# Matrix products of a graph network: resident and streamed slices interleaved, node sums, norms and the dense tail in two parts

### What does this kernel compute?

```python
x = _layernorm(x + _L0_gnn_ref(x, L0_gnn_weight, src, dst, edge_type_16))   # per-relation weights, summed over edges
x = _layernorm(x + _L1_gnn_ref(x, edge_index, 3125, W, b))                  # mean over incoming edges, then a dense layer
x = _layernorm(x + _L2_gnn_ref(x, edge_index, edge_weight))                 # one weighted sum over edges
x = _layernorm(x + _L3_gnn_ref(x, edge_index, edge_weight, fc_w, b, a))     # scattering features, dense layer, PReLU
```

### What does the change do?

**Order of slices.** Resident are now groups 4, 5 and 6; streamed are 0, 1, 2, 3, 7 and the last. Slices, no longer groups, take turns: in five cycles of eight, streamed and resident slices stand as S S R S R S S R (`SEQ`), and then come the five slices of the last group. Streamed groups alternate between PSUM banks 0 and 1, resident ones use bank 6. Each resident slice has its own semaphore. SyncE issues the first product's loads as: five resident, two streamed, five resident, three streamed, five resident, then the other streamed ones.

**Two parts.** Chunks 0 to 15 and 16 to 24 are parts. The first sums by nodes stand ahead of position 33 of `SEQ` (`FIRST_AT`), and each part has its own copy, norm and semaphore count. A product starts when part one of its input is there, and waits for part two at its sixth slice (position 5). Results go straight to `u1` to `u4`, `x2`, `x3` in `kept`; `cur` and ScalarE's copy of it go. In the mean layer the first sums by nodes move one group earlier.

**Tail.** `feats` and the transposed features lie in resident slots that are free by then. VectorE makes the first pair during product 5, and part one of the second pair after the first sums by nodes. Eleven of the 14 transposed units are issued inside product 5, ahead of positions 18, 20, ..., 30, 38, 39, 40 and 42. The dense matmuls come bank by bank behind it, and bias, PReLU, norm and store run for each part.

**Loops.** TensorE's products are written out five times; ScalarE's loop covers k = 2 to 4 and SyncE's k = 2 to 5.

```diff
+S_GROUPS = [0, 1, 2, 3, 7]
+R_GROUPS = [4, 5, 6]
+for cycle in range(len(S_GROUPS)):
+    own_s, own_r = S_SLICES[5 * cycle:5 * cycle + 5], R_SLICES[3 * cycle:3 * cycle + 3]
+    SEQ += [own_s[0], own_s[1], own_r[0], own_s[2], own_r[1], own_s[3], own_s[4], own_r[2]]
+SEQ += [(GROUPS - 1, cg) for cg in range(CG)]
+DONE = sorted(range(GROUPS), key=lambda g: POS[g, CG - 1])
+PARTS = [(0, FIRST), (FIRST, CH)]
+FIRST_AT = 33
...
@@ sync
+            def load(k, n):
+                g, cg = STREAM[n]
+                sp.wait_ge(slice_used, SLICES * k + CG + POS[STREAM[n - CG]] + 1 if n >= CG else SLICES * (k - 1) + CG + SLICES - CG + n + 1)
...
-            sp.wait_ge(own_put, 2)
-            load_product(1, True)
+            sp.wait_ge(x_ready, 1)
+            keep(0)
+            load(1, 0)
+            load(1, 1)
+            keep(1)
+            for n in range(2, CG):
+                load(1, n)
+            sp.wait_ge(own_put, 2)
+            keep(2)
+            for n in range(CG, len(STREAM)):
+                load(1, n)
...
@@ vector
-            for k in range(2, KP):
-                v.wait_ge(slice_used, CG * GROUPS * (k + 1) + CG)
-                v.wait_ge(cur_kept, k - 1)
-                v.tensor_copy(cur[:, 0:FIRST, :], node_sums[:, 0:FIRST, :])
-                v.wait_ge(node_put, k + 1)
-                v.tensor_copy(cur[:, FIRST:, :], node_sums[:, FIRST:, :]).then_inc(x_ready, 1)
+            for k, u in ((2, u1), (3, u2), (4, u3)):
+                for i, (a, b) in enumerate(PARTS):
+                    v.wait_ge(node_put, 2 * k + 1 + i)
+                    v.tensor_copy(u[:, a:b, :], node_sums[:, a:b, :]).then_inc(cur_ready, 1)
...
+            v.wait_ge(slice_used, last_used + POS[R_GROUPS[0], CG - 1] + 1)
+            pair(0, 0, CH, ((u1, u2), (u3, u2)))
+            v.wait_ge(slice_used, last_used + POS[R_GROUPS[1], CG - 1] + 1)
+            for i, (a, b) in enumerate(PARTS):
+                v.wait_ge(node_put, 11 + i)
+                v.tensor_copy(u4[:, a:b, :], node_sums[:, a:b, :]).then_inc(cur_ready, 1)
+                v.wait_ge(cur_ready, 11 + i)
+                pair(1, a, b, ((u2, u4), (u4, u3)))
...
@@ tensor
+            def product(k, x, between):
+                pe.wait_ge(cur_ready, 2 * k - 1)
+                for i, (g, cg) in enumerate(SEQ):
+                    if i == POS[S_GROUPS[0], FIRST // CI]:
+                        pe.wait_ge(cur_ready, 2 * k)
+                    if i == FIRST_AT:
+                        pe.wait_ge(product_copied, GROUPS * k + FIRST_GROUPS)
+                        by_nodes(ident2[:, :], 0)
+                    between(i)
...
+                    for ci in range(CI):
+                        c = cg * CI + ci
+                        o = ps[F * (c % 2):F * (c % 2) + F, BANK[g], 0:blocks * BLK].rearrange("p (b d) -> p b d", d=BLK)
+                        last = pe.matmul(o, x[:, c, :], m[:, :, ci, :], start=(c < 2), stop=(c >= CH - 2))
+                    last.then_inc(slice_used, 1)
+                pe.wait_ge(product_copied, GROUPS * k + GROUPS)
+                by_nodes(ident2[:, :], 1)
...
+            product(KP - 1, u3, turns)
+            pe.wait_ge(cur_ready, 11)
+            pe.wait_ge(ft_copied, 11)
+            fc_sums(0)
+            pe.wait_ge(feats_ready, 6)
+            for u in range(11, 14):
+                turn(u)
+            fc_sums(1)
+            pe.wait_ge(ft_copied, 14)
+            fc_sums(2)
+            fc_sums(3)
```

More of the change, by code:

```diff
@@ L511, in _ @@
             sp.sem_inc(slice_used, CG)
[L513 to L520, removed]
             for n, (g, cg) in enumerate(FIRST_ORDER):
@@ L527, in _, with keep @@
                     sp.dma_start(ring[:, n % CG, :], counts_t[0][g, cg]).then_inc(landed[n % CG], 16)
-            def keep(g):
+            def keep(r):
                 for cg in range(CG):
[L531 to L539, removed]
+                    sp.dma_start(resident[:, CG * (RES - 1 - r) + cg, :], weights_t[0][R_GROUPS[r], cg]).then_inc(resident_landed[r][cg], 16)
@@ L725, in _, with group_out @@
             put_out(NF - 1, (NF - 1) % 2, q, q2)
[L727 to L735, removed]
+            def group_out(k, g):
+                width = LASTB * BLK if g == GROUPS - 1 else GN
+                act.wait_ge(slice_used, SLICES * k + CG + POS[g, CG - 1] + 1)
+                act.copy(y_t[:, g * GN:g * GN + width], ps[:, BANK[g], 0:width]).then_inc(product_copied, 1)
             def norm(n, squares):
@@ L1149, in _, with means_add @@
             v.wait_ge(x_ready, 1)
-            for p in range(GROUPS):
+            def means_add(p):
                 width = LASTB * BLK if p == GROUPS - 1 else GN
@@ new lines, in pair @@
+            def pair(j, a, b, places):
+                before = 2 * (j + (a > 0))
+                for i, (one, other) in enumerate(places):
+                    v.tensor_tensor(feats[j][:, a:b, i, :], one[:, a:b, :], other[:, a:b, :], ALU.subtract).then_inc(diff_ready, 1)
+                for i in range(2):
+                    v.wait_ge(diff_ready, before + i + 1)
+                    v.scalar_tensor_tensor(out=feats[j][:, a:b, i, :], in0=feats[j][:, a:b, i, :], scalar=-1.0, in1=feats[j][:, a:b, i, :],
+                                           op0=ALU.mult, op1=ALU.max).then_inc(feats_ready, 1)
@@ new lines, in _, with turn @@
+            for k in range(1, KP - 1):
+                product(k, kept[:, k - 1, :, :], lambda i: None)
+            def turn(u):
+                j, q = u // 7, u % 7
+                if turn_bank(u) == 7 and u:
+                    pe.wait_ge(ft_copied, u)
+                for c in range(4 * q, min(4 * q + 4, CH)):
+                    last = pe.transpose(ps[:, turn_bank(u), P * (c % 4):P * (c % 4) + P], feats[j][:, c, :, :].rearrange(FLAT), ident[:, :])
+                last.then_inc(ft_put, 1)
@@ new lines, in turns, with fc_sums @@
+            def turns(i):
+                for u, at in TURN_AT.items():
+                    if at == i:
+                        pe.wait_ge(feats_ready, 2 if u < 7 else 4)
+                        turn(u)
+            product(KP - 1, u3, turns)
+            def fc_sums(bank):
+                chunks = range(8 * bank, min(8 * bank + 8, CH))
+                for j in range(3):
+                    for c in chunks:
+                        x = (ft0[:, P * c:P * c + P], y_t[:, c * PC:c * PC + P], ft1[:, P * c:P * c + P])[j]
+                        last = pe.matmul(ps[:, FC_BANKS[bank], F * (c % 8):F * (c % 8) + F], x, fc_t[:, (1, 0, 2)[j], :],
+                                         start=(j == 0 and c % 8 == 0), stop=(j == 2), skip_group_check=True)
+                last.then_inc(fc_put, 1)
```

276 lines of the change are left out of this document (151 added, 125 removed).

### What did one profiled run look like?

The page is one execution under the profiler, slowest core; times in us unless marked ns, Lnnn a source line. Parts: engine busy times, 40 slices in busy tenths (PEclk is TensorE's granted clock), DMA queues, the critical chain, the costliest instruction groups (busy, mean ns, idle before and its releaser), DMA issues.

```text
span 1622.4 us, 27166 instructions
## 1 busy us (share of the span) xinstructions
PE 1267.0 (78%) x7594; PEld 914.9 (56%) x7595; DVE 856.9 (53%) x3124; ACT 786.7 (48%) x1595; POOL 800.0 (49%) x842
## 2 busy tenths in 40 slices
PE   6587776777777777777677774998697999999994
PEld 3376665666666666666566663555344555555564
DVE  4787778878687787868687772222202000000033
ACT  4487777878687787878687871000001000000001
POOL 2477777777777777777777777760000000000000
PEclk9799999999899998989898895899798999999996
DMA  9348767678697877877896769898997787878740
GB/s 284 132 68 127 121 97 116 105 118 122 106 132 115 119 106 106 124 112 115 115 136 102 114 106 200 326 395 322 420 372 276 296 324 307 328 304 326 305 158 20
DMA packets 235679, 307.36 MB, mean 189 GB/s; under 512 B 189184, under 2 KB 192532, under 8 KB 235524
## 3 DMA queue, kind: packets, MB, share of 16 engines
q1 hardware_dynamic: 206444, 278.38, 66.1%
q0 software_dynamic: 26176, 26.63, 9.6%
q10 hardware_dynamic: 2904, 0.94, 0.4%
HBM read 211.95 MB, written 93.91 MB: 189 GB/s over the span
## 4 chain that ended last, share of the span: by engine, by line
PE 39%; POOL 18%; DMA 14%; issue 10%; DVE 9%; ACT 4%; SPq 2%; DVEq 1%; ACTq 1%; POOLq 0%
POOL body L604 18%; PE ps L1454 18%; PE ps L1330 7%; DMA body<-rel_rows,body 7%; DMA body<-weights_t 5%; PE ps L1421 5%; PE ps L1340 3%; ACT body L699 2%; DVE body L957 2%; PE ps L1465 2%; DVE body L953 2%; SPq L487 2%; DVE body L965 1%; PE ps L1521 1%; PE ps L1228 1%
## 5 line engine op out<-in xcount | busy, mean ns | idle before, releaser
L604 POOL DMA_INDIRECT body<-rel_rows,body x806 | 787.8, 977 | 245.9 <-issue 239.8
L1330 PE MATMUL ps<-body 128*128 128x175 f32 (+5 forms) x2418 | 493.3, 359 | 188.3 <-ACT body L699 170.9
L1330 PEld LDWEIGHTS ps<-body 128*128 128x128 f32 (+1 forms) x2418 | 382.6, 174 | 267.1 <-issue 215.7
L699 ACT ACTIVATE body<-body 128x175 f32<-128x175 bf16 (+3 forms) x808 | 327.6, 477 | 143.0 <-DVE body L957 134.1
L1454 PE MATMUL ps<-body 128*64 128x375 f32 (+1 forms) x2250 | 365.3, 463 | 33.9 <-DVE body L1105 23.5
L1454 PEld LDWEIGHTS ps<-body 128*64 128x64 f32 x2250 | 180.4, 136 | 215.3 <-issue 143.4
L1340 PE MATMUL ps<-body 128*128 128x65 f32 x1612 | 224.7, 286 | 58.2 <-DMA body<-rel_rows,body 54.9
L1340 PEld LDWEIGHTS ps<-body 128*128 128x128 f32 x1612 | 212.6, 205 | 84.5 <-issue 70.9
L957 DVE TENSOR_SCALAR body<-body 128x175 bf16<-128x175 f32 (+3 forms) x808 | 238.3, 355 | 0.7 <-issue 0.5
L692 ACT COPY body<-ps 128x950 f32 x203 | 197.4, 972 | 65.1 <-DVE body L933 64.7
L965 DVE TENSOR_SCALAR body<-body 128x128 f32<-128x128 f32 x806 | 180.1, 300 | 82.5 <-PE ps L1340 80.7
(11 more groups left out here) (183 smaller groups left out, 478.2 us busy)
## 6 DMA issues: line engine op xcount, KB each, us to landing
body<-weights_t SPq DMA_DIRECT2D x140, 937.5 KB, 8.0
weights_t<-body SPq DMA_DIRECT2D x120, 312.5 KB
counts_t<-body SPq DMA_DIRECT2D x120, 312.5 KB
body<-counts_t SPq DMA_DIRECT2D x40, 937.5 KB, 8.9
body<-rel_rows,body POOLq DMA_INDIRECT x806, 6.2
rel_rows<-body SPq DMA_DIRECT2D x12, 1024.0 KB, 5.9
body<-weights_t_last SPq DMA_DIRECT2D x25, 312.5 KB, 5.5
weights_t_last<-body SPq DMA_DIRECT2D x5, 312.5 KB
```

The costliest lines, as they stand in the source:

```text
L604: pool.indirect_dma_start(out=gathered[:, b % 2, G * k + s, 0:F], out_offset=None, in_=y_dram[:, :], in_offset=bass.IndirectOffsetOnAxis(a ...
L699: last = act.activation(key_w[:, b, KO[s]:KO[s] + KW[s]], key_b[:, b, KO[s]:KO[s] + KW[s]], ACT.Copy, scale=e_stage[:, half, s0 + s, 2:3])
L1330: last = pe.matmul(ps[:, 2 * b + m, CH * SUB[s][0]:CH * SUB[s][1]], sel[:, b, s, :], key[:, b, KO[s]:KO[s] + KW[s]], start=(s == 0), stop= ...
```

### What were the times without the change?

| | us |
|---|---|
| median of three runs | 1623.4 |
| profiled execution, its own time | 1624.14 |
| its span | 1622.4 |
| start of products 1 to 5 on TensorE | 1150.41, 1245.40, 1326.76, 1407.49, 1488.72 |
| end of the fifth product's sums by nodes | about 1568 |

### Faster or slower?

Faster: a run takes 2.3% less time than it did.

| | us | n |
|---|---|---|
| kernel before, median | 1623.45 | 4 |
| changed kernel, median | 1584.41 (1581.12 to 1588.57) | 4 |
| ratio | 0.9765, 95% interval 0.9738 to 0.9791 | |
| forecast | 1589, range 1575 to 1603 | |

The account below looks back on a forecast made before the run. TensorE, busy 78% of the span, was read as the bound, with transfers binding product 1. Products 2 to 4 -12.6, product 1 -4.7, product five +3.3, tail -20.3 sum to -34.3 us: 1589, range 1575 to 1603.

Parts of the forecast that it names:

- Product 1: First product: transfers in issue order stop TensorE twice, until 1157.6 and 1175.8; second product starts 4.7 us earlier.
- Tail: Dense stretch behind product five: bank by bank, final chain in two parts, 34.3 us in place of 54.6, 20.3 less.
- Norm: Between first and second product: norm leaves TensorE's path, its parts lying beside slices; TensorE idled 10.78 us for it before.
- Like boundaries: In each product, eight more boundaries joining slices on the same array half: 1.3 us a product, between 0 and 2.5.
- The wait for the first streamed pair: Early in products 2 to 4: loads still wait for the last group's slices, 0.8 us of wait stays (0 to 1.5).
- Transposes in product 5: Eleven transposed units moved into the fifth product: 4.5 us plus about 1 for cut paired runs; product 3.3 us longer.
- Half clock in the tail: Rival, chance 0.10: the tail's dense matmuls run at the lower clock, +11 us, 1600.
- Half clock in product five: Rival, chance 0.02: transposes before slices from position 18 to 30 lower the clock there, +22 us, 1611.
- The load order binds less: Rival, chance 0.07: in product 1 only the total of transfers binds; product 2 starts 10.7 us better, 1579.
- The parts do not overlap: Rival, chance 0.10: VectorE's or ScalarE's fixed order holds part one back; handshakes and second norm part return, 1598.
- Instruction supply: Rival, chance 0.05: fetching TensorE's five written-out products stops it, 16 fetches of 5.5 us adding 88 us, 1677.

Follow-up runs that it names:

- the experiment with the whole input: The changed kernel, but each product waits at its start for both parts of its input; built to end 485.4 us against 474.9, ratio 0.983.
- the alternating kernel: The changed kernel, but the array half a matmul uses alternates through the whole order of slices; built to end 465.1 us against 474.9, ratio 0.973.

### Why was the prediction right, and where its terms missed?

The sum was 34.3 us and the stretch that it speaks of lost 36.9. Three steps were right in mechanism, two of them with some luck in the size.

- *Product 1.* The stops were forecast to end at 1157.6 and 1175.8, and ended at 1156.98 and 1175.35. Landings in issue order held: eight loads later is 18.37 us later, 2.30 each. The earlier start of the product (1141.11) bought nothing. But everything ran 1.3 to 1.6 us earlier than before, so against that the stops ended about 1 us late; from the second stop to product 2 it took 63.8 us instead of 64.9, as slices were cheaper. The two cancel.
- *Tail.* Part one ends at +22.8 behind 1549.96 (forecast +22.9), part two at +30.3 (+29.8), and the dense matmuls at +17.8 (+18.4). Part two took 0.6 us more than forecast and the store 0.9 less (3.6 for 4.5).
- *Norm.* It is off TensorE's path, and the experiment with the whole input prices that.

Three terms were mis-sized.

- *Like boundaries.* I took 1.3 us a product between 0 and 2.5. Forty slices took 66.2 us (54.77 for 33, and 14.73 less a wait of 0.35 and 2.99 of last group for seven), 0.5 over the 65.7 of before. I had both ends, but chose the middle because I judged no row nearer; counting pairs in each run gives 104 as before, and so 65.7.
- *The wait for the first streamed pair.* 0.8 us forecast; the rows at 1315.16 and 1317.47 show 0.23 and a few tenths inside. The small last slices land 3.3 us behind their issue (median of the page) where they took 5.5; that this is why the next pair comes sooner is my reading, and no run isolates it. With the like boundaries this makes up the 3.6 us that products 2 to 4 gained beyond forecast.
- *Transposes in product 5.* A unit costs 0.59 us there (1496.45 to 1497.04), not 0.44. Eleven cost 8.35, not 5.5: the transposes themselves are 6.2, where 4.5 were forecast, and what is left beside them is 2.2, where I took 1 for broken pairs. That offsets part of the better products.

The rivals. *Half clock in the tail*: 1550 to 1568 ran at 1.00, 2.4 GHz. *Half clock in product five*: 1496 to 1524 ran at 1.00. The Trainium skill ("TensorE: Matmul & The Clock Gate", Part 4, PE-mode transpose) says that transposes do not count as busy as matmuls do; the trace does not bear this out as a danger here, as even 7.7 us of transposes with waits, in the kernel with all of them in the tail, kept 1.00. So moving the transposes into the product was not what kept the clock up. That kernel's tail differs from the old one in two more things: it has no idle above 0.77 us, where the old one had 2.42 ahead of the low stretch, and its transposes stand in blocks instead of alternating with matmuls. No run separates the two. An idle not much longer than 2.42 does stand before a low stretch elsewhere: in the changed kernel's trace one of 3.37 us ended at 1137.06, and then:

```profile
1138.50:1145.00 6.50, 5.41 (x22) 3.26 (x23) 5.26 (x10) 0.90 (x2) 0.00 (x0) 0.50 1.01 418
```

Why the old tail then stayed at 0.51 for some 17 us while TensorE was busy is not settled. Transposes among its matmuls may have held the clock down, but from 1594 on the same mix ran at 1.00. No run brought that state back. *The load order binds less*: the forecast order binds, and issuing in the order of use gave 9.9 of the 10.7 us priced. *The parts do not overlap*: they do. *Instruction supply*: from product 2 to the end of product 5 the instruction queue moved 16 packets that were not there before, and products 3 and 4 show no idle of TensorE but the 0.35 ahead of the last sums and one of 0.23:

```profile
q8 instruction: 16, 0.26, 0.3%
```

What I had not seen is where the tail's 20.7 us come from. I counted the new tail from its own parts, which was right, but did not say what made the old one long. Moving eleven units of transposes into the product took 8.2 us out of the tail and put 8.35 into product 5, so it is no gain. Two parts are worth 5.5. Of the 7 us that remain, 6.6 are TensorE's: 32.6 us from the end of product 5 to the last dense matmul before, 26.0 with all transposes in the tail (1541.29 to 1567.3), with features ready ahead and the clock at 1.00. In the kernel before:

```profile
1576.00:1593.00 17.00, 17.00 (x85) 16.78 (x85) 6.86 (x4) 4.36 (x8) 0.00 (x0) 0.51 0.00 0
```

```profile
1599.16 1.23 PE L1521 MATMUL ps<-fc_t,body 128*128 128x64 f32 x10
```

An estimate from these rows: 17 us at 0.51 held what takes 8.7 at 1.00, so the lower clock cost about 8.3 us and the idle ahead of it 2.4. The kernel with its transposes behind the product loses some 4 us of that again, 2.1 of them in waits for ScalarE. By this estimate the clock is the largest gain in the tail. The sum has no term for it: it priced the new tail at 1.00, with the half clock as a rival.

### What carries over to other kernels?

When a product streams part of its operand and keeps the rest, let slices take turns, not groups, and issue the first loads in the order of use: a resident block loaded early for later use stalls what is needed now. Where two matmuls share the array by column halves, count pairs over the whole order, and choose the half by a running counter where the sum does not care. Work that is moved into the busy time of an engine that is itself the bound is not hidden; price it there as well as where it came from. Where a stretch to be replaced ran at the lower clock, name that as a term of the sum.

### What did the runs show of the hardware?

A change of PSUM bank between two matmuls of different halves cost at most 0.02 us: in the alternating kernel the bank changes 24 times in 33 slices, which took 52.9 us where the pairs make 52.4. A matmul without a partner costs the time of a pair, 0.631 us: 1.90 us a slice of five against 1.60. A unit of four transposes cost 0.59 us among matmuls on column halves and 0.44 among full-width ones. Transposes alone, with waits of 0.2 us and one of 0.77, kept 2.4 GHz for 7.7 us. An idle of 5.62 us was followed by 5.4 us at 1.2 GHz (0.50) with TensorE busy, and one of 3.37 us by a stretch at 0.50 as well.
